# Issuing the five 32-row mixing products of the second layer in two bundles

## The chip, the cores and the metric

The kernel runs on one NeuronCore of a Trainium2 chip. The metric is the device time of one execution in microseconds; lower is better. The engines are TensorE (PE in the profile; PEld are its weight loads), VectorE (DVE), ScalarE (ACT) and GpSimd (POOL), with SyncE (SP) for DMA.

## The reference

Two layers over B = 32 sequences of L = 64 tokens with C = 256 channels. Layer 1 is cross-attention of x over context and x, with a norm and an MLP. Layer 2 is an RWKV-like block. The part that matters here is the start of layer 2:

```
xa  = layernorm(x);  sx = shift(xa) - xa
t   = tanh((xa + sx * maa_x) @ maa_w1)        # [B, L, 5, 32]
m_f = t[:, :, f] @ maa_w2[f]                  # five products, 32 -> 256
x_f = xa + sx * (maa_f + m_f)                 # f = 0 w, 1 k, 2 v, 3 r, 4 g
w = time_decay + tanh(x_0 @ decay_w1) @ decay_w2
k = x_1 @ Wk.T;  v = x_2 @ Wv.T;  r = x_3 @ Wr.T;  g = silu(x_4 @ Wg.T)
```

Then comes a scan over time with an 8 x 8 state a head, a group norm, the output projection, and a gated feed-forward part.

## The kernel before

**Tiling.** Eight groups of four sequences, 256 tokens each (T = 256, two halves of 128 channels, H = 2). All is kept channel-major, so a product of 256 channels out is two matmuls of 128 x 256 into the two halves of one PSUM bank. In float32 the trace shows each of them as two instructions: a mixing product is four matmul records, a 256 x 256 projection eight.

**Staging.** The work is software-pipelined over groups. Each engine has its own function `both(g0, g1, g2)`, called ten times: g0 is the group in attention and MLP (first layer), g1 the group in the mixing, projections and scan of the second layer, g2 the group in its closing part. Eight of the ten calls hold a g1. The order on each engine is written out by hand, and the engines meet by counting semaphores. TensorE's `both` (lines 604 to 654) begins with the projections of g0 and with `maa(g1)`, and then has a loop of n = 0 to 10. In each step it issues `scores(n, g0)` first, then what else belongs there: `proj("k")` at 3, `proj("r")` at 4, then `mix(MIX_ORDER[n], g1)` for n < 5, then `v_proj` at 0, `w_out(g2)` at 1, `proj("v")` at 2, `decay1` at 5, `turn_probs(n - 3)` from 3 on, `turn_xc(g2)` at 5.

**The mixing products.** MIX_ORDER is (2, 1, 3, 0, 4): v, k, r, w, g. Products 0 to 3 read 32 rows each of `th` and `maa_w2` on partitions 32 f to 32 f + 31, so each uses its own row group of the array. Product 4 has tiles of its own, `thg` and `maa_w2g`, on partitions 0 to 31. Scores of step n use the row group n mod 4 (L404, and the mask row, L406).

**Banks.** A list gives the use of each PSUM bank in turn; `room` waits until the use before has been freed, `taken` until this use has been. The three that matter:

```
["xa", "mix1", "mix0", "r", "vr0", "vr3", "vr6"],
["maa", "mix3", "k", "decay1", "vc", "vr1", "vr4", "vr7"],
["mix2", "v", "mix4", "decay2", "bonus", "vr2", "vr5", "yc", "var", "rstd"],
```

So mix 4 needs v freed (by VectorE's `v_low`, L1076, in its step 3, behind `row_max(3)` and ScalarE's `v_high`), and r needs mix 0 freed.

**The other engines.** VectorE takes each mixing product in step n with `mix_m(MIX_ORDER[n])` (L1070), behind `row_max(n)` (L967) and `reciprocals(n - 1)`. In step 0 it goes on with `gated(g2)` (L1147, L1151), whose result z is what `w_out` (L340) waits for in step 1. GpSimd adds xa in step n (L893), which releases the projection. ScalarE makes `th` and `thg` (L723, L724) and the exponentials of the scores (L688).

Of the kernel before, what the change touches and what calls it, by code (L numbers as in the profile page):

```python
# [17 lines left out]
B, L, C = 32, 64, 256  # L18
# [4 lines left out]
MAA = 5  # L23
DM, DD = 32, 64
# [29 lines left out]
def build(nc, io):  # L54
# [5 lines left out]
    with ExitStack() as ctx:  # L60
        def sb(name, shape, dt=f32):
            return ctx.enter_context(nc.sbuf_tensor(name, shape, dt))
# [12 lines left out]
        w2 = sb("w2", [P, FC, C])  # L75
        maa_w1 = sb("maa_w1", [P, H, MAA * DM])
        maa_w2 = sb("maa_w2", [P, C])
        maa_w2g = sb("maa_w2g", [DM, C])
        decay_w1 = sb("decay_w1", [P, H, DD])
        decay_w2 = sb("decay_w2", [DD, C])  # L80
        wr, wk, wv, wo, fwk, fwv = (sb(n, [P, H, C]) for n in ("wr", "wk", "wv", "wo", "fwk", "fwv"))
# [59 lines left out]
        sx = sb("sx", [P, H, GB, L])  # L141

        g_wide = xc[:, :, :, :].rearrange("p h b l -> p (h b l)")[:, 0:TT * C].rearrange("p (t c) -> p t c", t=TT)
        th, thg = sb("th", [P, T]), sb("thg", [DM, T])

        mixed_g = sb("mixed_g", [P, H, T])
        mixed = [kv[:, S - MAA + MIX_ORDER.index(f), :, :].rearrange("p (h b) l -> p h (b l)", h=H)
# [27 lines left out]
        def psum(use):  # L175
            return bank[BANK_OF[use][0]]
# [136 lines left out]
        def _(pe):  # L313
# [162 lines left out]
            def maa(g):  # L476
                pe.wait_ge(xx_done, g + 1)
                room(pe, "maa", g)
                for k in range(H):
                    mm(psum("maa")[:, 0:T], maa_w1[:, k, 0:P], xx[:, k, :], start=k == 0, stop=k == H - 1)  # L480
                for k in range(H):
                    last = mm(psum("maa")[0:DM, T:2 * T], maa_w1[:, k, P:P + DM], xx[:, k, :],
                              start=k == 0, stop=k == H - 1)
                filled(last, "maa")

            def mix(f, g):
                if f == MIX_ORDER[0]:
                    taken(pe, "maa", g)
                room(pe, f"mix{f}", g)
                for h in range(H):  # L490
                    if f < 4:
                        w, x = maa_w2[32 * f:32 * f + 32, h * P:(h + 1) * P], th[32 * f:32 * f + 32, :]
                    else:
                        w, x = maa_w2g[:, h * P:(h + 1) * P], thg[:, :]
                    last = mm(psum(f"mix{f}")[:, h * T:(h + 1) * T], w, x, start=True, stop=True)  # L495
                filled(last, f"mix{f}")

            def decay1(g):
                pe.wait_ge(mixed_done, g * MAA + MIX_ORDER.index(0) + 1)
# [104 lines left out]
            def both(g0, g1, g2):  # L604

                a, b, c = (g is not None for g in (g0, g1, g2))
                if a:
                    q_proj(g0)
                    k_proj(0, g0)
                    k_proj(1, g0)  # L610
                if b: turn_xa(g1)
                if a: v_proj(0, g0); v_proj(1, g0, [0])
                if c: turn_rstd(g2)
                if b:
                    if first(g1):
                        pe.wait_ge(l1_w, 16 * len(L1_LOADS))
                        pe.wait_ge(l1_const, L1_CONST)
                    maa(g1)
                for n in range(NS + 3):
                    if a and n < NS: scores(n, g0)  # L620
                    if b and n == 3: proj("k", 1, wk, g1)
                    if b and n == 4: proj("r", 3, wr, g1)
                    if b and n < MAA: mix(MIX_ORDER[n], g1)
                    if a and n == 0: v_proj(1, g0, [1])
                    if c and n == 1: w_out(g2)
                    if b and n == 2: proj("v", 2, wv, g1)
                    if b and n == 5: decay1(g1)
                    if a and n >= 3: turn_probs(n - 3, g0)
                    if c and n == 5: turn_xc(g2)
                    if b and n == 6: decay2(g1)  # L630
                    if b and n == 7: v_centred(g1)
                    if a and n == R + 3: attend(0, g0)
                    if c and n == 7: ffn_key(g2)
                    if b and n == 8: bonus_sum(g1); v_rep(0, g1)
                    if b and n == 9: v_rep(1, g1); v_rep(2, g1)
                    if b and n == 10: v_rep(3, g1)
                    if c and n == 10: ffn_recept(g2)
                if a: attend(1, g0)
                if b: v_rep(4, g1)
                if a: out_proj(g0)  # L640
                if b: v_rep(5, g1)
                if c: ffn_value(g2)
                if b: v_rep(6, g1); v_rep(7, g1)
                if a: turn_norm(g0)
                if b: gate_proj(g1)
                if a: mlp_up(0, g0); mlp_up(1, g0)
                if b: y_sum(0, g1)
                if a: mlp_up(2, g0); mlp_up(3, g0)
                if b: y_sum(1, g1)
                if a: mlp_down(0, g0, range(FC // 2))  # L650
                if b: y_centred(g1)
                if a: mlp_down(0, g0, range(FC // 2, FC))
                if b: variance(g1)
                if a: mlp_down(1, g0)
# [12 lines left out]
        def _(act):  # L667
# [53 lines left out]
            def maa_tanh(g):  # L721
                full(act, "maa", g)
                fn(th[:, :], psum("maa")[:, 0:T], ACT.Tanh)  # L723
                freed(fn(thg[:, :], psum("maa")[0:DM, T:2 * T], ACT.Tanh), "maa")  # L724

            def decay_tanh(g):
                full(act, "decay1", g)
# [611 lines left out]
```

## Time and profile before

| | us |
|---|---|
| median of 3 runs | 800.64 |
| lowest to highest | 798.13 to 802.95 |
| span of the profiled execution | 805.8 |

| engine | busy us | share of the span |
|---|---|---|
| PE | 694.1 | 86% |
| PEld | 526.9 | 65% |
| DVE | 487.9 | 61% |
| ACT | 290.0 | 36% |
| POOL | 298.8 | 37% |

The profile is of one execution. Its own device time is not given beside its span; the span alone is longer than the three timed runs. A busy TensorE is not one at its peak, since matmuls overlap and their ends are modelled; the starts are what one reads. The mean granted TensorE clock over the span was 0.831 of full speed. A matmul record of 256 columns lasts 374 ns at full clock and 0.63 us at half.

### The profile page before, as it was taken

Reading aid. Unit: us, or ns where it says so; the run is one execution under the profiler, and the core shown is the slowest. Engines: PE = TensorE matmul, PEld = TensorE weight load, DVE = VectorE, ACT = ScalarE, POOL = GpSimd, SP = SyncE. Lnnn points to the kernel's source line nnn. Section 1 sums busy time; section 2 is a strip of 40 time slices with the busy share of each in tenths; the row PEclk is TensorE's granted clock in tenths of the full one; section 3 lists DMA queues with packets and bytes.
Section 4 is the critical chain, followed back from the end, with each engine's and each line's share of the span. In section 5 each row is a group of like instructions: output and inputs, shape, how many; then the busy total and the mean of one; then the engine's idle time right before and its main releaser. Section 6 shows DMA issues by size and latency. Waiting matters only on the chain.

```text
span 805.8 us, 11874 instructions
## 1 busy us (share of the span) xinstructions
PE 694.1 (86%) x4304; PEld 526.9 (65%) x4304; DVE 487.9 (61%) x949; ACT 290.0 (36%) x896; POOL 298.8 (37%) x244
## 2 busy tenths in 40 slices
PE   4969996999979987999979997999799997777544
PEld 4758764877768765776768776876587676545223
DVE  3334338566866687554876569566866469535832
ACT  3543332434533553332533452435243342202001
POOL 1420247124740565033740365135722255121700
PEclk9679668989989998956889878999998678959756
DMA  8310001000010000100010000100010000000000
GB/s 311 129 40 7 2 1 40 1 1 1 1 34 26 0 0 16 43 0 0 0 27 32 0 0 0 59 1 2 1 33 1 0 2 1 14 0 1 13 1 13
DMA packets 11577, 17.23 MB, mean 21 GB/s; under 512 B 1712, under 2 KB 7952, under 8 KB 11408
## 3 DMA queue, kind: packets, MB, share of 16 engines
q1 hardware_dynamic: 10960, 16.30, 6.2%
q8 instruction: 22, 0.36, 0.2%
q10 hardware_dynamic: 576, 0.42, 0.2%
q14 instruction: 19, 0.16, 0.1%
HBM read 14.61 MB, written 2.10 MB: 21 GB/s over the span
## 4 chain that ended last, share of the span: by engine, by line
PE 66%; DVE 23%; issue 7%; POOL 1%; ACT 1%; DMA 1%; DVEq 0%; ACTq 0%; POOLq 0%
PE bank L321 11%; PE bank L404 9%; PE bank L466 6%; PE bank L495 5%; PE bank L340 5%; DVE kv L1105 5%; PE bank L416 4%; PE bank L455 3%; DVE kv L1101 3%; PE bank L331 2%; DVE prob L998 2%; PE bank L376 2%; PE bank L349 2%; PE bank L406 2%; PE bank L430 2%
## 5 line engine op out<-in xcount | busy, mean ns | idle before, releaser
L688 ACT ACTIVATE prob<-bank,nmax 128x128 f32<-128x128 f32 x256 | 90.6, 366 | 131.9 <-DVE nmax L967 131.9
L908 POOL TENSOR_TENSOR kv<-r,kv 128x512 f32<-128x512 f32 x64 | 101.5, 1601 | 53.5 <-DVE kv L1105 53.5
L893 POOL TENSOR_TENSOR kv<-kv,xa 128x512 f32<-128x512 f32 x32 | 39.0, 1218 | 174.2 <-DVE kv L1070 174.2
L1105 DVE TENSOR_TENSOR_SCAN kv<-w_sh,kv 128x512 f32<-128x512 f32 x64 | 96.9, 1514 | 2.2
L404 PE MATMUL bank<-k_T,q_T 32*128 32x128 f32 x512 | 89.0, 322 | 0.9 <-ACT prob L688 0.8
L404 PEld LDWEIGHTS bank<-k_T,q_T 32*128 32x128 f32 x512 | 74.9, 221 | 20.6 <-issue 17.7
L868 POOL TENSOR_TENSOR prob<-prob,rden 128x512 f32<-128x512 f32 x64 | 68.5, 1075 | 49.6 <-DVE rden L972 49.6
L967 DVE TENSOR_REDUCE nmax<-bank 128x4 f32<-128x512 f32 x64 | 44.1, 689 | 66.4 <-PE bank L406 65.7
L466 PE MATMUL bank<-w,prob_T 128*128 128x256 f32 x256 | 60.2, 384 | 0.0
L466 PEld LDWEIGHTS bank<-w,prob_T 128*128 128x128 f32 x256 | 47.5, 190 | 14.7 <-issue 9.2
L881 POOL TENSOR_TENSOR rstd_ln<-vare,power 128x2 f32<-128x2 f32 x16 | 11.2, 699 | 121.2 <-DVE vare L1034 121.1
L688 ACT ACTIVATION_READ_ACCUMULATOR prob<-bank,nmax 128x1 f32 x256 | 51.9, 203 | 0.0
L531 PE MATMUL bank<-v_hi,rep 128*128 128x512 f32 x64 | 34.5, 539 | 17.5 <-DVE kv L1101 17.5
L416 PE MATMUL bank<-ident,prob 128*128 128x128 f32 x256 | 48.5, 322 | 0.3 <-DVE prob_T L976 0.3
L416 PEld LDWEIGHTS bank<-ident,prob 128*128 128x128 f32 x256 | 33.8, 162 | 21.8 <-issue 17.3
L1070 DVE SCALAR_TENSOR_TENSOR kv<-bank,cols,sx 128x256 f32<-128x256 f32 x64 | 27.7, 474 | 27.1 <-PE bank L495 27.0
L495 PE MATMUL bank<-th,maa_w 32*128 32x256 f32 x128 | 42.0, 479 | 0.7 <-ACT thg L724 0.7
L1101 DVE TENSOR_TENSOR kv<-k,bank 128x504 f32<-128x504 f32 x64 | 42.6, 665 | 0.0
L716 ACT ACTIVATE prob_T<-bank,b 128x256 f32<-128x256 f32 x64 | 26.9, 472 | 25.7 <-PE bank L455 25.5
L340 PE MATMUL bank<-wo,z 128*128 128x256 f32 x64 | 27.7, 609 | 6.0 <-DVE z L1151 6.0
L976 DVE COPY prob_T<-bank 128x512 f32<-128x512 f32 x32 | 21.8, 680 | 17.1 <-PE bank L416 17.0
L321 PE MATMUL bank<-xk,fwk 128*128 128x256 f32 x64 | 22.1, 504 | 10.8 <-DVE xr L1060 10.8
(189 smaller groups left out, 1472.2 us busy)
## 6 DMA issues: line engine op xcount, KB each, us to landing
h_T<-in_h_T SPq DMA_DIRECT2D x8, 512.0 KB, 4.9
x_tok<-in_x SPq DMA_DIRECT2D x8, 256.0 KB, 4.3
out<-o SPq DMA_DIRECT2D x8, 256.0 KB, 2.2
mask_i<-in_mask SPq DMA_DIRECT2D x8, 128.0 KB, 4.4
w<-in_w SPq DMA_DIRECT2D x1, 1024.0 KB, 9.0
kv<-in_rep SPq DMA_DIRECT2D x1, 512.0 KB, 8.2
rows<-in_rows ACTq DMA_DIRECT2D x1, 384.0 KB, 4.9
kv<-in_q_w SPq DMA_DIRECT2D x1, 256.0 KB, 2.9
```

The source lines that it names most:

```text
L321: last = mm(psum(use)[:, m * T:(m + 1) * T], w[:, k, m * P:(m + 1) * P], x[:, k, :], start=k == 0, stop=k == H - 1)
L340: last = mm(psum(use)[:, t * C:(t + 1) * C], x[:, k, t * P:(t + 1) * P], w[:, k, :], start=k == 0, stop=k == H - 1)
L404: mm(out[:, j * P:(j + 1) * P], q_T[32 * r:32 * r + 32, h, b, :, :], k_T[32 * r:32 * r + 32, h, b, :], start=j == 0, stop=False, skip_grou ...
L416: last = nc.tensor.transpose(psum(f"p{n}")[:, j * P:(j + 1) * P], prob[:, n % 4, j, :], ident[:, :])
L466: last = mm(psum(f"mlp{t}")[:, 0:C], hid[:, k, t * P:(t + 1) * P], w2[:, k, :], start=k == 0, stop=k == FC - 1)
L495: last = mm(psum(f"mix{f}")[:, h * T:(h + 1) * T], w, x, start=True, stop=True)
L688: last = fn(prob[:, n % 4, j, :], psum(f"s{n}")[:, j * P:(j + 1) * P], ACT.Exp, bias=nmax[:, n, j:j + 1], accum_out=den[:, n, j:j + 1])
L868: tt(p, p, rden[:, n, :].unsqueeze(2).broadcast_to([P, 4, KEYS]), mult).then_inc(prob_done, 1)
L908: tt(states, r1[:, :, :, :].rearrange("p h b l -> p (h b) l"), states, mult).then_inc(rs_done, 1)
L967: nc.vector.tensor_reduce(nmax[:, n, :], psum(f"s{n}")[:, :].rearrange("p (j k) -> p j k", j=4), AX.X, amax, negate=True).then_inc(nmax_do ...
L1101: freed(tt(kv[:, t, :, 1:L], k1[:, :, :, 0:L - 1].rearrange("p h b l -> p (h b) l"), psum(f"vr{t}")[:, :].rearrange("p (a l) -> p a l", l= ...
L1105: nc.vector.tensor_tensor_scan(states, w_sh[:, :, :, :].rearrange("p h b l -> p (h b l)"), states, 0.0, mult, add).then_inc(state_done, 1)
```

## The change

The five products keep their order of use, their banks and their sizes. TensorE issues mix 2, 1 and 3 together in step 0 and mix 0 and 4 together in step 3, the halves outside and the products inside, so that neighbours in the queue use different row groups and banks. `thg` and `maa_w2g` move from partitions 0 to 31 to partitions 32 to 63 of tiles twice as high, so that mix 4 does not share a row group with mix 0, and the columns of `maa` that feed `thg` are written to partitions 32 to 63 of the bank. Nothing else moves on any engine.

```diff
-        maa_w2g = sb("maa_w2g", [DM, C])
+        maa_w2g = sb("maa_w2g", [2 * DM, C])[DM:2 * DM, :]
...
-        th, thg = sb("th", [P, T]), sb("thg", [DM, T])
+        th, thg = sb("th", [P, T]), sb("thg", [2 * DM, T])[DM:2 * DM, :]
...
-                    last = mm(psum("maa")[0:DM, T:2 * T], maa_w1[:, k, P:P + DM], xx[:, k, :],
+                    last = mm(psum("maa")[DM:2 * DM, T:2 * T], maa_w1[:, k, P:P + DM], xx[:, k, :],
...
-            def mix(f, g):
-                if f == MIX_ORDER[0]:
+            def mix_together(fs, g):
+                for f in fs:
+                    room(pe, f"mix{f}", g)
+                for h in range(H):
+                    for f in fs:
+                        if f < 4:
+                            w, x = maa_w2[32 * f:32 * f + 32, h * P:(h + 1) * P], th[32 * f:32 * f + 32, :]
+                        else:
+                            w, x = maa_w2g[:, h * P:(h + 1) * P], thg
+                        last = mm(psum(f"mix{f}")[:, h * T:(h + 1) * T], w, x, start=True, stop=True)
+                        if h == H - 1:
+                            filled(last, f"mix{f}")
+
+            def mixes(n, g):
+                if n == 0:
                     taken(pe, "maa", g)
...
+                    mix_together(MIX_ORDER[0:3], g)
+                if n == 3:
+                    mix_together(MIX_ORDER[3:5], g)
...
-                    if b and n < MAA: mix(MIX_ORDER[n], g1)
+                    if b: mixes(n, g1)
...
-                freed(fn(thg[:, :], psum("maa")[0:DM, T:2 * T], ACT.Tanh), "maa")
+                freed(fn(thg, psum("maa")[DM:2 * DM, T:2 * T], ACT.Tanh), "maa")
```

## Rows read from the trace of the kernel before

**Rows 1.** The page: the span, and the shares of the chain that ended last.
```profile
span 805.8 us, 11874 instructions
...
PE 66%; DVE 23%; issue 7%; POOL 1%; ACT 1%; DMA 1%; DVEq 0%; ACTq 0%; POOLq 0%
```

**Rows 2.** Busy us by engine in two stretches; behind them PEclk, DMA share, GB/s.
```profile
255.20:285.80 30.60, 30.40 (x171) 22.05 (x171) 21.26 (x49) 14.33 (x65) 14.61 (x14) 1.00 0.00 0
...
345.50:372.90 27.40, 27.40 (x76) 18.86 (x74) 11.19 (x28) 7.82 (x35) 7.50 (x8) 0.50 0.00 0
```

**Rows 3.** TensorE's timeline (start us, us, what), steps 1 to 4 of the fastest pass.
```profile
262.49 1.99 PE L340 MATMUL bank<-wo,z 128*128 128x256 f32 x8 [0.20 <-DVE z L1151]
...
265.07 0.48 PE L495 MATMUL bank<-th,maa_w 32*128 32x256 f32 x1
265.18 0.38 PE L404 MATMUL bank<-k_T,q_T 32*128 32x128 f32 x2
...
265.40 0.38 PE L406 MATMUL bank<-mask,ones 1*128 1x512 bf16 x1
...
266.13 1.99 PE L321 MATMUL bank<-kv,wv 128*128 128x256 f32 x8
...
269.05 0.38 PE L406 MATMUL bank<-mask,ones 1*128 1x512 bf16 x1
269.35 1.99 PE L321 MATMUL bank<-kv,wk 128*128 128x256 f32 x8
271.28 1.13 PE L495 MATMUL bank<-th,maa_w 32*128 32x256 f32 x4
...
276.15 1.13 PE L495 MATMUL bank<-thg,maa_w2g 32*128 32x256 f32 x4
277.20 0.66 PE L416 MATMUL bank<-ident,prob 128*128 128x128 f32 x4
```

**Rows 4.** Half clock, steps 2 and 3; last, all mix 4: ns min/median/max.
```profile
352.71 0.63 PE L406 MATMUL bank<-mask,ones 1*128 1x512 bf16 x1
...
354.08 3.78 PE L321 MATMUL bank<-kv,wv 128*128 128x256 f32 x8
...
359.66 0.63 PE L406 MATMUL bank<-mask,ones 1*128 1x512 bf16 x1
360.22 3.78 PE L321 MATMUL bank<-kv,wk 128*128 128x256 f32 x8
...
L495 PE MATMUL bank<-thg,maa_w2g x32: 374/374/541, 106.8 to 731.5; 32*128 32x256 f32 x32
```

**Rows 5.** TensorE's timeline of the last pass, which has no scores.
```profile
710.56 2.08 PE L495 MATMUL bank<-th,maa_w 32*128 32x256 f32 x8 [0.73 <-ACT thg L724]
...
719.54 2.07 PE L495 MATMUL bank<-th,maa_w 32*128 32x256 f32 x4
721.54 3.44 PE L321 MATMUL bank<-kv,wv 128*128 128x256 f32 x8
...
728.82 1.96 PE L321 MATMUL bank<-kv,wr 128*128 128x256 f32 x8 [1.06 <-DVE kv L1070]
```

**Rows 6.** TensorE's timeline: first pass, and attention's column-tiled products.
```profile
88.73 0.79 PE L495 MATMUL bank<-th,maa_w 32*128 32x256 f32 x2
88.94 0.63 PE L404 MATMUL bank<-k_T,q_T 32*128 32x128 f32 x2
...
296.81 1.10 PE L430 MATMUL bank<-prob_T,v_z 128*32 128x64 f32 x64
```

**Rows 7.** Timelines: z and w_out of the second pass; VectorE, fastest pass, step 3.
```profile
175.91 0.69 DVE L1151 TENSOR_TENSOR z<-z,gate 128x512 f32<-128x512 f32 x1
177.67 3.78 PE L340 MATMUL bank<-wo,z 128*128 128x256 f32 x8
...
269.46 0.69 DVE L967 TENSOR_REDUCE nmax<-bank 128x4 f32<-128x512 f32 x1 [0.83 <-PE bank L406]
...
270.15 0.66 DVE L1076 TENSOR_TENSOR v_lo<-bank,v_hi 128x512 fp32r<-128x512 f32 x1
```

More of the change, by code:

```diff
@@ L481, in maa @@
                 for k in range(H):
-                    last = mm(psum("maa")[0:DM, T:2 * T], maa_w1[:, k, P:P + DM], xx[:, k, :],
+                    last = mm(psum("maa")[DM:2 * DM, T:2 * T], maa_w1[:, k, P:P + DM], xx[:, k, :],
                               start=k == 0, stop=k == H - 1)
                 filled(last, "maa")
-            def mix(f, g):
-                if f == MIX_ORDER[0]:
-                    taken(pe, "maa", g)
[L489 to L496, printed above, removed]
+            def mix_together(fs, g):
[12 more added lines that the diff above has]
+                if n == 0:
+                    taken(pe, "maa", g)
+                    mix_together(MIX_ORDER[0:3], g)
+                if n == 3:
+                    mix_together(MIX_ORDER[3:5], g)
             def decay1(g):
```

## The prediction

> **What bounds the kernel now.** I read four views, in this order. First the page: its span and its shares of the chain of work that ended last. TensorE carries 66% of that chain and VectorE 23%, so TensorE time on the path is what pays [rows 1]. Second, busy time by stretch, laid over the mixing part of each pass. I call "pass" one call of `both` that holds a group of the second layer; there are eight, and the stretch from the `maa` product to the centring of v holds the steps n = 0 to 6 and all five mixing products. The same 171 matmuls take 30.6 us in the fastest pass, at a granted clock of 1.00, and TensorE is busy in 30.40 of them; the stretch is full. [...] Third, TensorE's timeline in the fastest pass, which is where the reader sees what each mixing product costs and what follows it [rows 3], then the same steps at half clock [rows 4]. Fourth, the places that show products on different row groups next to each other [rows 5, 6], and VectorE's rows for what the new order will wait on [rows 7].
>
> **How a mixing product's price is read.** What counts is how much earlier the next full-height product would start without it, so I take differences of starts.
>
> Step 4 (mix 4). It starts at 276.15 and the transposes behind it at 277.20: 1.05 us [rows 3]. All eight passes ran this one at full clock: the 32 matmuls of mix 4 have a median of 374 ns (a half-clock one takes 0.63 us), and the distance is 1.05 to 1.11 in all of them [rows 3, 4]. After the change nothing stands there: 8 x 1.06 = 8.5 us removed.
>
> Step 2 (mix 3). It does not cost its whole length today, because it runs beside the scores: its first matmul starts at 265.07 and two score products start at 265.18, the mask product at 265.40 [rows 3]. The price is the distance from the mask product to the v projection, 266.13 - 265.40 = 0.73, less the same distance in step 3 where no mixing product lies between, 269.35 - 269.05 = 0.30: 0.43 us at full clock. At half clock it is (354.08 - 352.71) - (360.22 - 359.66) = 1.37 - 0.56 = 0.81 [rows 4]. Four passes ran it at full clock, three at half, and in the last pass, which has no scores, it costs its whole 2.00 (719.54 to 721.54) [rows 5]. Sum: 4 x 0.43 + 3 x 0.81 + 2.00 = 6.15 us.
>
> Step 1 (mix 1). It is as long as mix 4, but behind it `w_out` waits for z: 0.20 us of idle, released by VectorE, at 262.49 [rows 3]. z comes from VectorE's gating after mix 2, which does not move. So taking mix 1 away from step 1 gives nothing there; TensorE only waits longer, some 1.2 us instead of 0.2. Where the clock was low there is something: z ended at 175.91 + 0.69 = 176.60 and `w_out` started at 177.67 [rows 7], where 0.14 us after z is usual (the spacing in the fastest pass), so 0.93 us; the same reading gives 0.35 and 0.06 in two other passes and zero in the rest (this is the first and largest of the three). The first pass runs mix 1 beside the next scores [rows 6] and the last beside mix 2 [rows 5]. Sum: 1.34 us.
>
> **What is added.** Step 0 now holds mix 2, mix 1 and mix 3, twelve matmuls on three row groups and three banks, and step 3 holds mix 0 and mix 4, eight on two. Does a second row group cost time? The last pass shows it: with no scores between them, mix 2 and mix 1 already ran as eight matmuls in 2.08 us, and the four of mix 3 took 2.07 at the same clock [rows 5]. Two cost as much as one. For three, the nearest row is the first pass, where two mixing products, the last of mix 1 and the first of mix 3, start together at 88.73 and scores of a third row group at 88.94 while they run [rows 6]. Column groups go further. The k projection's eight matmuls of 256 columns span 1.99 us, 0.23 apart ((1.99 - 0.374) / 7) [rows 3]; 64 of 64 columns, one after the other, would take 64 x 0.058 = 3.7 us, and 64 on four column groups took 1.10 [rows 6]. So the bounds for the second and third product of a step are 0 and their full streaming time, 4 x 0.23 = 0.92 us each at full clock. I take 0, plus some 0.03 for their staggered starts: nearly all rows stand there. The place of mix 2 matters most, since z hangs on it. In the new order its last matmul is the tenth of twelve; side by side that costs it nothing, in single file it would come 6 x 0.23 = 1.4 us late.
>
> [...] The rows show the first matmul of mix 3 starting before score products that stand ahead of it in the program [rows 3]. [...]
>
> **New waits.** Step 3 asks for room in the bank of v before mix 4, so TensorE now waits for `v_low`. In the fastest pass that subtraction runs from 270.15 to 270.81 and mix 0 starts at 271.28 [rows 3, 7]: 0.47 us to spare. It follows row_max(3), which follows scores(3), so it moves with TensorE and the margin stays; at half clock the k projection between them is twice as long. I price the wait at 0, with an upper bound of 0.66 (one whole such subtraction) a pass, 5 us in all, since behind the waiting mix 0 the whole queue would stand. Mix 1 and mix 3 need banks that VectorE and ScalarE free before mix 2 can start anyway. VectorE, ScalarE and GpSimd keep their order, so early products only sit full in their banks; `thg` on partitions 32 to 63 and the `maa` output below it keep their sizes. Mix 4's matmuls last 374 ns at full clock on partitions 0 to 31 and those of other row groups the same within the modelled ends (1.13 us for four in either case, [rows 3]), so I take 0 here, and 0.1 us a pass in either direction as the bound. The larger tiles change no transfer's bytes.
>
> **What is late next.** Step 4's and step 2's gains pass on as long as TensorE leads. In the last pass they do not all: the r projection waits 1.06 us for VectorE's mix 0 to leave its bank [rows 5]; following that pass, v starts 2.0 earlier, k and mix 0 1.3, and the decay product 2.3, against the 3.1 that the terms hold. I take 0.8 off. In all: 8.5 + 6.15 + 1.34 - 0.8 = 15.2 us. The profiled execution has a span of 805.8, already 5.2 above the median of the runs (800.64; 798.13 to 802.95), so what lies around the span can't be read and I scale: 790.6 / 805.8 x 800.64 = 785.5. I say 786.
>
> **Rivals.** (a) Only step 4 pays. If step 2's gain runs into VectorE's statistics, or if the new wait on `v_low` eats it, 8.5 us stay: 797.3, scaled 792. Against it: VectorE waits 0.83 us for the mask product of step 3 [rows 7], more than the 0.43 to be passed on.
>
> (b) The clock gets worse; this one ends slower. Place: `w_out` in step 1, where TensorE will idle about 1 us longer. For it: in the pass of [rows 4] the clock fell to 0.50 at 345.5, just ahead of this point, after a step of thin products, and stayed low for 27.4 us [rows 2]. A stretch as long costs half its length, 13.7 us. One more leaves 15.2 - 13.7: 799. Two more cost 27.4 and decide: 818.0, scaled 813. Against it: the work behind it gets denser, as thin 32-row products leave steps 2 and 4. [...]
>
> (c) The clock gets better, by the same denser steps. One low stretch of 27.4 us fewer gives 13.7 more: 776.9, scaled 772.
>
> (d) Three row groups don't run side by side (the change doesn't do what it says). Mix 2 ends 1.4 late and z with it, step 3 grows by 0.92, steps 2 and 4 give 0.43 and 1.06: +0.8 a pass, 6.6 in all at full clock, scaled 807. Against it: [rows 5, 6].
>
> **How the numbers follow.** Forecast (780 to 790) 0.63; (a) 0.13; (b) with one stretch 0.08, with two 0.05; (c) 0.08; (d) 0.03. Half a per cent, 4.0 us, is about what a measurement of this kernel tells from no change. Faster by more than that: forecast, (a), (c), 0.84. Within it: (b) with one, 0.08. Slower: (b) with two and (d), 0.08. The range reaches down towards (c) and up over (a) to (b) with one stretch: 776 to 800, and leaves out 0.16.
>
> **What would show it.** TensorE's timeline of a fast pass should have twelve matmuls in step 0 from the first mix 2 to the v projection in about the 1.05 us of today, eight in step 3 in 1.05 to 1.10, none in steps 1, 2 and 4; the wait before `w_out` grows from 0.20 to about 1.2; no wait on `v_low`; the 30.6 us stretch becomes 29.1. Twelve matmuls in over 2 us would prove (d), a TensorE wait ended by `v_low` (a), and more low-clock time in the stretches (b). The forecast is wrong if the stretches shrink and the span does not.

## The result: 767.93 us, faster than the whole range

The changed kernel has a median of 767.93 us over four runs (764.45 to 771.12). The kernel before, timed on the same chip, had 801.63 (798.13 to 802.95). The ratio is 0.965, with a 95% interval of 0.958 to 0.972. I had said 786, range 776 to 800: the direction was right, the gain was 33.7 us instead of 15, and its source was not the one I forecast. The ratios here and below compare the faster executions of each kernel, because some executions run over 1.5% longer at a lower granted clock (`b_two`: 804.52 us at 0.834, 773.20 at 0.870), while the medians given beside them are over all runs.

The page of the kernel after (span; granted TensorE clock in 40 slices of the span; shares of the chain that ended last):

```profile
span 762.6 us, 11886 instructions
...
PEclk9678998999989998999989998999989998869755
...
PE 62%; DVE 27%; issue 8%; ACT 1%; POOL 1%; DMA 1%; DVEq 0%; ACTq 0%; POOLq 0%
```

The clock row of the kernel before:

```profile
PEclk9679668989989998956889878999998678959756
```

The 5s and 6s in the middle of the row before (slices 5 and 6, 18 and 19, 32) are gone. VectorE's share of the chain rose from 23% to 27% as TensorE's fell [rows 1]. The mean granted clock of the two executions (the view by core, kernel before first):

```profile
die 0 (median of its cores): 805.8 us, clock 0.831
```

```profile
die 0 (median of its cores): 762.6 us, clock 0.888
```

The clock shows two levels: of the 4028 stretches of 0.2 us of the execution before, 2636 read 1.00 and 1333 read 0.50, and of the 3813 after, 2933 and 833. The few others lie at the steps between the two. So time at the low level is 2 x (1 - mean) x span: 272 us before, 171 after. That is 101 us less at half speed, worth up to 50 us of matmul work, an estimate: half of it, if the work there takes twice as long. It is not the luck of one execution: the four runs after had clocks of 0.880 to 0.888, and the 25 runs of the kernel before that were timed beside the experiments 0.827 to 0.855. The profiled execution after took 764.45 us, 1.85 around its span. It is the fastest of the four, while the profiled one before, with a span of 805.8, was longer than any timed run of its kernel, so the two spans differ by 43.2 us and the medians by 33.7; what follows takes the 43.2 apart.

**Where it went, by stretch.** Busy time by engine from each pass's `maa` product to the centring of v (in turn: window, its length, PE, PEld, DVE, ACT and POOL busy with instruction counts, PEclk, DMA share, GB/s). Kernel after, passes 1, 2, 3 and 8 of eight, then the sum over all eight; the last line is the same sum over what lies between these stretches:

```profile
80.80:105.80 25.00, 24.98 (x157) 18.39 (x158) 14.37 (x33) 15.00 (x66) 14.44 (x13) 1.00 0.00 1
154.60:184.00 29.40, 28.23 (x169) 20.56 (x170) 21.29 (x48) 13.42 (x61) 13.76 (x13) 1.00 0.00 1
239.10:270.00 30.90, 29.87 (x170) 21.64 (x171) 21.30 (x48) 13.46 (x61) 13.80 (x13) 0.94 0.00 0
...
664.60:689.50 24.90, 19.74 (x73) 13.07 (x73) 11.91 (x27) 2.93 (x6) 7.02 (x7) 0.69 0.00 1
sum 231.90, PE 220.44 PEld 158.98 DVE 154.65 ACT 98.80 POOL 104.37; mean PE 27.56 PEld 19.87 DVE 19.33 ACT 12.35 POOL 13.05
...
sum 449.90, PE 351.47 PEld 278.92 DVE 305.50 ACT 153.72 POOL 172.88; mean PE 43.93 PEld 34.86 DVE 38.19 ACT 19.21 POOL 21.61
```

Kernel before, passes 1 and 4, and the same two sums:

```profile
80.90:121.10 40.20, 40.20 (x159) 28.39 (x159) 14.71 (x34) 15.46 (x66) 14.62 (x13) 0.65 0.00 1
...
339.40:385.20 45.80, 45.80 (x170) 31.78 (x171) 22.47 (x51) 15.46 (x66) 15.60 (x14) 0.64 0.00 0
...
sum 292.00, PE 286.33 PEld 201.05 DVE 158.86 ACT 107.27 POOL 112.90; mean PE 35.79 PEld 25.13 DVE 19.86 ACT 13.41 POOL 14.11
...
sum 432.90, PE 347.08 PEld 275.18 DVE 298.11 ACT 146.93 POOL 168.89; mean PE 43.39 PEld 34.40 DVE 37.26 ACT 18.37 POOL 21.11
```

The mixing stretches shrink by 60.1 us and the rest grows by 17.0: together the 43.2 between the two spans. Read by pass, with the time at half clock in brackets (kernels before and after):

| pass | before, us | after, us |
|---|---|---|
| 1 | 40.2 (28.0) | 25.0 (0.0) |
| 2 | 34.2 (8.0) | 29.4 (0.0) |
| 3 | 30.6 (0.0) | 30.9 (3.4) |
| 4 | 45.8 (32.7) | 29.4 (0.0) |
| 5 | 36.3 (12.2) | 30.9 (3.4) |
| 6 | 33.9 (6.8) | 30.7 (3.4) |
| 7 | 42.5 (25.6) | 30.7 (3.4) |
| 8 | 28.5 (18.7) | 24.9 (15.5) |

Half-clock time in these stretches falls from 132 to 29 us. Half of the 103 us is 51.5, if all of TensorE's work there is twice as long at half clock, as the eight matmuls of `w_out` nearly were, 3.78 against 1.99 us. By this estimate 86% of the 60.1 is clock, and 8.6 us is what the new order saved at a given clock.

**The new order itself.** TensorE's timeline of the second pass, kernel after, at full clock throughout (start, us, what; in brackets the idle time before and what ended it):

```profile
154.64 1.13 PE L480 MATMUL bank<-bonus,maa_w 128*128 128x256 f32 x4 [0.48 <-DVE bonus L1068]
...
157.68 0.38 PE L406 MATMUL bank<-mask,ones 1*128 1x512 bf16 x1
157.89 1.14 PE L495 MATMUL bank<-th,maa_w 32*128 32x256 f32 x12
158.96 0.50 PE L386 MATMUL bank<-qkv_hi,h_hi 128*128 128x256 f32 x2
...
162.37 1.99 PE L340 MATMUL bank<-wo,z 128*128 128x256 f32 x8 [1.13 <-DVE z L1159]
...
165.29 0.38 PE L406 MATMUL bank<-mask,ones 1*128 1x512 bf16 x1
165.59 1.99 PE L321 MATMUL bank<-kv,wv 128*128 128x256 f32 x8
...
168.82 1.99 PE L321 MATMUL bank<-kv,wk 128*128 128x256 f32 x8
170.74 0.48 PE L495 MATMUL bank<-th,maa_w 32*128 32x256 f32 x1
170.75 0.48 PE L495 MATMUL bank<-thg,maa_w2g 32*128 32x256 f32 x1
...
188.51 2.02 PE L321 MATMUL bank<-xk,fwk 128*128 128x256 f32 x4 [1.91 <-DVE xr L1068]
```

Twelve matmuls on three row groups take 1.14 us. The v projection follows the mask product by 0.30. `w_out` waits 1.13 for z. The two products of step 3 start together, at 170.74 and 170.75. Its last line is `ffn_key`, 33.87 us after `maa`; in the fastest pass before, the same distance was 34.25. So a full-clock pass is only 0.38 us shorter, although its mixing stretch is 1.2 shorter. Two of VectorE's rows of that pass say how the rest was lost (kernel after):

```profile
169.62 0.66 DVE L1084 TENSOR_TENSOR v_lo<-bank,v_hi 128x512 fp32r<-128x512 f32 x1
...
179.61 1.00 DVE L1053 COPY xc<-edge 128x8 f32 x1 [1.38 <-PE bank L349]
```

and GpSimd's timeline of the same pass:

```profile
179.31 1.27 POOL L865 TENSOR_TENSOR x<-x_tok,rows 128x512 f32<-128x512 f32 x1
```

`v_lo` ends 0.46 us before the step-3 bundle starts, so there is no new wait. The 128x8 copy `xc`, on which `ffn_key` depends, now begins while GpSimd's `residual_mlp` runs and ends with it. In the fastest pass before, the copy stood at 281.32 and took 0.18 us, and that addition began at 281.39, just behind it. By tile (ns min/median/max, from when to when), kernel after:

```profile
L1053 DVE COPY xc<-edge x8: 174/1017/1125, 179.6 to 742.9; 128x8 f32 x4, 128x8 f32<-128x8 f32 x4
```

and before:

```profile
L1045 DVE COPY xc<-edge x8: 174/176/575, 198.5 to 787.9; 128x8 f32 x4, 128x8 f32<-128x8 f32 x4
```

Six passes pay some 0.83 us each, 5.0 of the 17.0 given back. The new order itself is thus worth about 8.6 - 5.0 = 3.6 us, an estimate. A whole pass, from one `maa` to the next, agrees that it is little: the third pass before took 84.21 us with 6.8 us at half clock, the second and the fourth after 84.44 and 84.38 with 10.2. The other 12 lie behind the centring. TensorE arrives there earlier, and meets VectorE. Its waits for `xr` in passes 2 to 7, in which the slow copy shows as well (us in total, times, longest), kernel before and then after:

```profile
PE bank L321 <- DVE xr L1060: 4.0, 3, 1.9
```

```profile
PE bank L321 <- DVE xr L1068: 11.3, 6, 1.9
```

Half-clock time is not less behind the centring than it was, about 140 us in either kernel. These 12 us were not taken apart further.

**The 0.34 us of step 0.** The first mixing matmul now starts 3.25 us after `maa` instead of 2.91. ScalarE's rows give a part (kernel before, then after):

```profile
257.60 0.36 ACT L724 ACTIVATE thg<-bank 32x256 f32<-32x256 f32 x1
```

```profile
157.18 0.37 ACT L732 ACTIVATE thg<-bank 32x256 f32<-32x256 f32 x1
```

`thg` ends 2.79 us after `maa` before and 2.91 after, so 0.12 us. The other 0.2 is a longer distance from the end of `thg` to the first matmul, 0.13 and then 0.34. `b_two` below, which issues one product in step 0, has 0.14 there. `l_early_empty`, which computes one product but first waits for the banks of three, has 0.34. So it goes with the waits for banks at the head of the bundle, and not with the multiplying.

### The profile page after: what moved, and what is told of

It reads as the page before. It is cut to its first block, busy times and chain, and to the rows that moved or that the text cites. A ratio compares the mean times of both kernels' runs of the same rounds, so it can differ in the third digit from the quotient of the medians.

```text
span 762.6 us, 11886 instructions
## 1 busy us (share of the span) xinstructions
PE 632.7 (83%) x4304; PEld 488.7 (64%) x4304; DVE 489.8 (64%) x949; ACT 288.3 (38%) x896; POOL 294.3 (39%) x244
## 4 chain that ended last, share of the span: by engine, by line
PE 62%; DVE 27%; issue 8%; ACT 1%; POOL 1%; DMA 1%; DVEq 0%; ACTq 0%; POOLq 0%
PE bank L321 10%; PE bank L404 7%; PE bank L466 7%; PE bank L455 6%; PE bank L340 4%; DVE kv L1113 4%; PE bank L416 4%; DVE kv L1109 3%; DVE prob L1006 2%; PE bank L331 2%; PE bank L376 2%; PE bank L495 2%; PE bank L349 2%; PE bank L548 2%; DVE ruk L1094 2%
## 5 line engine op out<-in xcount | busy, mean ns | idle before, releaser
L916 POOL TENSOR_TENSOR kv<-r,kv 128x512 f32<-128x512 f32 x64 | 98.9, 1559 | 54.0 <-DVE kv L1113 54.0
L1113 DVE TENSOR_TENSOR_SCAN kv<-w_sh,kv 128x512 f32<-128x512 f32 x64 | 99.2, 1550 | 2.2
L404 PE MATMUL bank<-k_T,q_T 32*128 32x128 f32 x512 | 78.0, 295 | 0.9 <-ACT prob L696 0.8
L404 PEld LDWEIGHTS bank<-k_T,q_T 32*128 32x128 f32 x512 | 65.4, 197 | 18.3 <-issue 15.0
L416 PE MATMUL bank<-ident,prob 128*128 128x128 f32 x256 | 43.1, 295 | 1.6 <-ACT prob_T L704 1.3
L416 PEld LDWEIGHTS bank<-ident,prob 128*128 128x128 f32 x256 | 31.4, 150 | 18.3 <-issue 14.1
L321 PE MATMUL bank<-xk,fwk 128*128 128x256 f32 x64 | 28.1, 616 | 17.7 <-DVE xr L1068 17.7
L340 PE MATMUL bank<-wo,z 128*128 128x256 f32 x64 | 26.0, 577 | 11.6 <-DVE z L1159 11.6
L321 PEld LDWEIGHTS bank<-xk,fwk 128*128 128x128 f32 x64 | 19.4, 317 | 23.6 <-DVE xr L1068 11.2
```

What stands on the lines that cost most here:

```text
L321: last = mm(psum(use)[:, m * T:(m + 1) * T], w[:, k, m * P:(m + 1) * P], x[:, k, :], start=k == 0, stop=k == H - 1)
L340: last = mm(psum(use)[:, t * C:(t + 1) * C], x[:, k, t * P:(t + 1) * P], w[:, k, :], start=k == 0, stop=k == H - 1)
L404: mm(out[:, j * P:(j + 1) * P], q_T[32 * r:32 * r + 32, h, b, :, :], k_T[32 * r:32 * r + 32, h, b, :], start=j == 0, stop=False, skip_grou ...
L416: last = nc.tensor.transpose(psum(f"p{n}")[:, j * P:(j + 1) * P], prob[:, n % 4, j, :], ident[:, :])
L916: tt(states, r1[:, :, :, :].rearrange("p h b l -> p (h b) l"), states, mult).then_inc(rs_done, 1)
L1113: nc.vector.tensor_tensor_scan(states, w_sh[:, :, :, :].rearrange("p h b l -> p (h b l)"), states, 0.0, mult, add).then_inc(state_done, 1)
```

## Experiments: which part holds the clock up

The first theory was thin time: a 32-row product alone on the array is time in which TensorE does little, and such time lets the clock fall. Its rivals: early readiness (waits fall elsewhere), and the order itself. Each ratio below is against the kernel before on the same chip, with its 95% interval.

**One bundle without the other.** `a_three` keeps the bundle of step 0:

```diff
-                if n == 3:
-                    mix_together(MIX_ORDER[3:5], g)
+                if n == 3 or n == 4:
+                    mix_together(MIX_ORDER[n:n + 1], g)
```

> Only the first bundle: mix 2, 1 and 3 together in step 0, mix 0 at step 3 and mix 4 at step 4 as before. Theory (thin time): TensorE's clock falls because too much of its time between w_out and the r projection goes into products that use 32 of 128 rows; the bundle takes two of them away, step 4 keeps one. Low-clock time between that of the two kernels, some 200 to 230 us in place of 274 and 173, clock 0.855 to 0.875, ratio to before 0.975 to 0.985. Rival (step 0 alone decides, because the clock fell at w_out and a bundle there keeps it up): the whole gain is here, ratio 0.965 to 0.97. Rival (the clock was luck): ratio 0.99, clock 0.83.

Measured: 777.36 us (773.47 to 779.28), ratio 0.972 (0.965 to 0.979); profiled clock 0.860, which makes 218 us at half clock. Clock and half-clock time are as the theory had them, the time lies between it and the first rival.

`b_two` keeps the bundle of step 3:

```diff
-                    mix_together(MIX_ORDER[0:3], g)
+                if n < 3:
+                    mix_together(MIX_ORDER[n:n + 1], g)
```

> Only the second bundle: mix 2, 1, 3 one a step in steps 0 to 2, mix 0 and 4 together in step 3. Theory (thin time): one thin product of 1.06 us less at step 4; the clock still falls at w_out in most passes, low-clock time 230 to 260 us, ratio 0.98 to 0.99. Rival (step 0 alone decides): no gain from the clock, ratio 0.995. Direct part at full clock, by the passes compared: 1.2 us a pass at most, of which 0.8 is lost again to VectorE.

Measured: 781.65 us, with runs from 773.2 to 804.52, ratio 0.975 (0.965 to 0.984), below what the theory and its rival had. By the middle values each bundle alone brings most of the gain. That the first is not all of it is fairly sure: its four runs lie above the four of `c_thin_back` (767.31 to 770.44), which has both bundles and was timed beside it. For `b_two` the runs spread too far to tell. Its profiled execution is the one of 804.52 us, clock 0.834; the other four had 0.857 to 0.870. So this is what one execution shows, and no reason for the medians: three passes have half-clock stretches of 27.3 us that begin 1.7 to 1.9 us before `w_out`, within 0.1 us of the start of the thin product that stands alone in step 1. In the kernel before, the clock fell ahead of `w_out` in three passes (2.7, 1.5 and 0.8 us), for 6.8, 27.3 and 17.1 us, and in a fourth 0.3 us ahead, for 3.4. Where the bundle of step 0 is in place (`after`, `a_three`), the clock is low for at most 0.14 us between the bundle and `w_out` in passes 2 to 7. Yet `a_three` has a stretch of 13.7 us as well, beginning within `w_out`.

**Thin time put back.** Extra products whose results nobody reads, in steps 1, 2 and 4 of the kernel after: `c_thin_back` with 32 rows, `d_full_back` with 128 (that kernel has `THIN = False`):

```diff
+            def filler(n, g, g2):
+                use, gu, f = {1: ("wo", g2, 1), 2: ("v", g, 3), 4: ("decay1", g, 4)}[n]
...
+                room(pe, use, gu)
+                for h in range(H):
+                    if THIN and f < 4:
+                        w, x = maa_w2[32 * f:32 * f + 32, h * P:(h + 1) * P], th[32 * f:32 * f + 32, :]
+                    elif THIN:
+                        w, x = maa_w2g[:, h * P:(h + 1) * P], thg
+                    else:
+                        w, x = maa_w2[:, h * P:(h + 1) * P], th[:, :]
+                    mm(psum(use)[:, h * T:(h + 1) * T], w, x, start=True, stop=True)
...
                     if b: mixes(n, g1)
+                    if b and n in (1, 2, 4): filler(n, g1, g2)
```

> The changed kernel with the thin time put back: the 32-row products of mix 1, 3 and 4 are issued a second time in steps 1, 2 and 4 (four matmuls each), into banks whose next product overwrites them; nothing reads them. All results and all waits are those of the changed kernel. Theory (thin time): the clock comes down to 0.83 to 0.85 and the time goes back to 0.985 to 1.0 of before. Rival (what counts is when products are ready and how TensorE's waits lie, not what it does meanwhile): clock stays at 0.88, time grows only by what the fillers take at steps 2 and 4, at most 8 x 1.5 = 12 us, ratio 0.965 to 0.98.

> The same as c_thin_back with fillers of the same number and width that use all 128 rows. Theory (thin time): rows in use are what holds the clock, so it stays at 0.88 or above and the time is that of the changed kernel plus at most 12 us, ratio 0.965 to 0.98, clearly below c_thin_back. Rival (any busy time in these steps costs the clock alike): the same time and clock as c_thin_back.

Measured: `c_thin_back` 768.46 us, 0.962 (0.955 to 0.968), clock 0.876; `d_full_back` 767.80, 0.962 (0.955 to 0.968), clock 0.889. With the thin products back in steps 1, 2 and 4, the kernel is as fast as without them. This brought down two things at once: the thin-time theory, since the clock did not go back to 0.831; and my sum, since 8 x 1.06 us of matmuls in step 4, and the others, cost nothing measurable when they are put back. In `d_full_back`, in passes 3 to 5, `ffn_key` comes 35.4 to 35.5 us after `maa`, against 33.9 in the full-clock passes after, so the fillers do delay the chain to there. The whole time is the same even so. The two fillers were expected to differ in time and did not. They do differ in clock, in all four runs of each: 0.876 to 0.878 with 32 rows, 0.884 to 0.889 with 128. In the mixing stretches of passes 2 to 7 the profiled executions have 24 us at half clock with the 32-row fillers and 1 with the 128-row ones; the kernel after has 14.

**Only the height changed.** `e_full_height` is the kernel before, in its old order, with the mixing products over all 128 rows:

```diff
-                    if f < 4:
-                        w, x = maa_w2[32 * f:32 * f + 32, h * P:(h + 1) * P], th[32 * f:32 * f + 32, :]
-                    else:
-                        w, x = maa_w2g[:, h * P:(h + 1) * P], thg[:, :]
+                    w, x = maa_w2[:, h * P:(h + 1) * P], th[:, :]
```

> The kernel before, its order and places untouched, with each mixing product read over all 128 rows of th and maa_w2 (so it sums the four mixing terms, and the values differ from the reference). Same number of matmuls, same columns; none of them can run beside the scores now. Theory (work in the array: what holds the clock is how much of the array is at work over a stretch, and the change puts more of it ahead of w_out): clock 0.87 to 0.90 and ratio to before 0.96 to 0.975, as the changed kernel, without any product moved. Rival (early readiness: VectorE and GpSimd starting sooner is what counts): clock 0.83, and since the overlap with the scores is lost at steps 0 and 2, ratio 1.00 to 1.01.

Measured: 763.70 us (759.61 to 767.75), ratio 0.959 (0.948 to 0.971), clock 0.880. The four runs had clocks of 0.875 to 0.901, seven of the kernel before on that chip 0.827 to 0.855. No product is bundled, none is moved, and the whole gain is there. Its first mixing product, in step 0, takes the time that four matmuls took with 32 rows (TensorE's timeline):

```profile
162.79 1.13 PE L492 MATMUL bank<-th,maa_w 128*128 128x256 f32 x4
```

and its mixing stretches (busy by engine, second pass and the sum of eight) run almost wholly at full clock, 23 us at half in place of 132:

```profile
159.50:190.40 30.90, 30.59 (x171) 22.94 (x171) 21.43 (x49) 14.18 (x65) 14.50 (x14) 1.00 0.00 1
...
sum 242.80, PE 238.11 PEld 177.10 DVE 157.21 ACT 103.85 POOL 109.64; mean PE 29.76 PEld 22.14 DVE 19.65 ACT 12.98 POOL 13.70
```

30.9 us is no shorter than the 30.6 of the fastest pass before [rows 2]. The sum is 49 us shorter than before's 292.0 for as many instructions in the same order: that is the clock. No other run isolates it as well. Two things change with the height, though, and no run varies them alone: the products no longer run beside the scores (the one of step 2 starts at 170.53, 0.31 us behind the mask product, where the 32-row one started 0.33 ahead of it [rows 3]), and their numbers differ.

**Early readiness without the work.** `l_early_empty` has the order, banks and semaphores of the kernel after, but of each bundle only the first product is computed; the others are one-row products into the same banks:

```diff
                     for f in fs:
+                        if f != fs[0]:
+                            continue
...
+                for f in fs[1:]:
+                    row = 32 * (f if f < 4 else 1)
+                    for j in range(4):
+                        last = mm(psum(f"mix{f}")[:, j * P:(j + 1) * P], ones[row:row + 1, :], ones[row:row + 1, :],
+                                  start=True, stop=True)
+                    filled(last, f"mix{f}")
```

> The changed kernel's order and readiness with the array work taken out of the bundles: in step 0 only mix 2 is computed, in step 3 only mix 0; the banks of mix 1, 3 and 4 are filled by one-row bf16 products (four of 128 columns each, so the mixing terms of k, r and g are 1 and the values differ from the reference). VectorE and everything behind it find their banks full as early as in the changed kernel, or a little earlier. Theory (work in the array ahead of w_out holds the clock): low-clock time back up to 230 to 270 us, clock 0.83 to 0.85, ratio to before 0.985 to 1.0. Rival (early readiness or the shape of the waits): clock 0.88, ratio 0.96.

Measured: 781.84 us (773.47 to 799.60), ratio 0.973 (0.967 to 0.980), between theory and rival. The profiled execution is the one of 799.60 us, clock 0.830; the other three had 0.847 to 0.858, against 0.880 to 0.888 after and 0.830 to 0.845 for the kernel before on that chip. The fourth pass and the sum of the mixing stretches in it:

```profile
337.10:375.40 38.30, 37.74 (x171) 26.81 (x171) 21.32 (x48) 13.81 (x61) 13.81 (x13) 0.73 0.00 0
...
sum 276.40, PE 265.92 PEld 189.10 DVE 158.16 ACT 103.72 POOL 108.08; mean PE 33.24 PEld 23.64 DVE 19.77 ACT 12.97 POOL 13.51
```

```profile
344.83 3.78 PE L340 MATMUL bank<-wo,z 128*128 128x256 f32 x8 [0.55 <-DVE z L1167]
```

By the medians 14 of the 33.7 us are lost, by the ratios a quarter (against 0.965) to a third (against the 0.959 of `n_product_outer`, timed beside it), though every consumer finds its product as early as in the kernel after. The line of its timeline shows `w_out` at half clock again. So early readiness alone does not hold the clock where the bundles held it; the multiplying is at least a good part of that. Most of the gain in time stays all the same, and no run says by what. The execution also gives a second reading of what the new order is worth without a better clock: with 270 us at half clock, against 273 before, its span is 797.7 instead of 805.8.

**The loop order in a bundle.** `n_product_outer`:

```diff
-                for h in range(H):
-                    for f in fs:
+                for f in fs:
+                    for h in range(H):
```

> The changed kernel with the loops of a bundle turned: each product's four matmuls together, mix 2, then 1, then 3 (products outside, halves inside). Theory (row groups run side by side whatever the order, as mix 2 and 1 of the last pass did in the kernel before): twelve matmuls in 1.1 to 1.2 us as now, ratio 0.96 to 0.97. Rival (neighbours in the queue must alternate): the bundle takes 2 us or more and z comes later, ratio 0.975 or above.

Measured: 766.38 us (763.71 to 774.32), 0.959 (0.952 to 0.966), clock 0.886. Four matmuls of one row group, then four of the next, still run side by side (its timeline):

```profile
158.30 1.15 PE L495 MATMUL bank<-th,maa_w 32*128 32x256 f32 x12
```

## Experiments: what the kernel after still loses

**The copy beside GpSimd.** `i_residual3` issues `residual_mlp` two steps earlier on GpSimd:

```diff
-                    if a and n == 5: residual_mlp(g0, par)
+                    if a and n == 3: residual_mlp(g0, par)
```

> The changed kernel with GpSimd's residual_mlp at its step 3 in place of 5. In the changed kernel VectorE's small copy into xc runs beside that instruction in six passes and takes 1.00 to 1.12 us in place of 0.17, at the head of the chain that leads to ffn_key. Theory (a collision takes back 0.83 us a pass): the copy is back at 0.17 to 0.2, ffn_key starts 0.8 earlier, ratio 0.959 to 0.962. Rival (it is hidden behind the scan): 0.965.

Measured: 750.72 us (748.92 to 754.37), 0.945 (0.935 to 0.954), clock 0.895. The copy, by tile:

```profile
L1053 DVE COPY xc<-edge x8: 174/175/177, 180.8 to 730.7; 128x8 f32 x4, 128x8 f32<-128x8 f32 x4
```

The overlap is gone and centring to `ffn_key` is back from 4.47 to 3.64 us. The gain over the kernel after is 17 us, three times the 6 x 0.83 that the copy explains. Between the two profiled executions it is 12.2 us, with 158 us at half clock instead of 171, worth up to 7: there, copy and clock together make it up.

**z first.** `g_z_first` puts VectorE's gating ahead of its first mixing addition:

```diff
-                    if b and n < MAA: mix_m(MIX_ORDER[n], g1)
                     if c and n == 0: gated(g2)
+                    if b and n < MAA: mix_m(MIX_ORDER[n], g1)
```

> The changed kernel with VectorE's gating of z ahead of its mix 2 in step 0, so that w_out waits less: z ends some 1.1 us earlier (mix 2 takes 0.9, and the second gating instruction, 1.27 us beside GpSimd's addition and 0.41 without, no longer runs beside it). Theory (waits on VectorE are what is left in a full-clock pass): up to 1.1 us in each of six passes, ratio to before 0.957 to 0.96. Rival (the next wait takes it, as it took step 4's): 0.965.

Measured: 741.87 us (741.64 to 748.25), 0.933 (0.925 to 0.942), clock 0.872. VectorE's timeline of the second pass, kernel after and then `g_z_first`:

```profile
159.03 0.88 DVE L1078 SCALAR_TENSOR_TENSOR kv<-bank,cols,sx 128x256 f32<-128x256 f32 x2 [0.25 <-PE bank L495]
159.82 1.59 DVE L1155 TENSOR_SCALAR z<-z,gn_half 128x256 f32<-128x256 f32 x2
161.54 0.69 DVE L1159 TENSOR_TENSOR z<-z,gate 128x512 f32<-128x512 f32 x1
```

```profile
160.19 0.73 DVE L1155 TENSOR_SCALAR z<-z,gn_half 128x256 f32<-128x256 f32 x2
161.05 0.69 DVE L1159 TENSOR_TENSOR z<-z,gate 128x512 f32<-128x512 f32 x1
161.66 0.87 DVE L1078 SCALAR_TENSOR_TENSOR kv<-bank,cols,sx 128x256 f32<-128x256 f32 x2
```

The gating pair drops from 1.59 to 0.73 us because GpSimd's addition no longer runs beside it, and `w_out` follows the mask product without a wait (TensorE's timeline of `g_z_first`):

```profile
162.35 0.38 PE L406 MATMUL bank<-mask,ones 1*128 1x512 bf16 x1
162.66 1.56 PE L340 MATMUL bank<-wo,z 128*128 128x256 f32 x6
```

Mixing bundle to `w_out` is 3.27 us instead of 4.48. Of the 26 us gained by the medians, 16.3 lie between the two profiled executions, and the traces name most of those. `w_out` comes 1.0 to 1.2 us earlier in each of passes 2 to 7, 6.6 together, and 3.2 earlier in the last. The half-clock stretches of 3.4 us at `w_out` in four passes are gone, and `ffn_key` comes another 6.5 earlier for it. The mean clock is no higher (0.872, 0.878 to 0.885 in the other runs): half-clock time stands behind the centring instead. The other 10 us were not traced.

**Filling the wait.** `h_fill_wait` leaves z late and puts one unread 128-row product into the wait:

```diff
+            def filler(g2):
+                if g2 is None:
+                    return
+                room(pe, "wo", g2)
+                for h in range(H):
+                    mm(psum("wo")[:, h * T:(h + 1) * T], maa_w2[:, h * P:(h + 1) * P], th[:, :], start=True, stop=True)
...
+                    if b and n == 1: filler(g2)
```

> The changed kernel with four full-height matmuls (as those of d_full_back, overwritten by w_out) in step 1 alone, where TensorE waits about 1.1 us for z anyway. They cost no time on the path. Theory (work in the array): the short falls of the clock at w_out, 3.3 us in four of eight passes of the changed kernel, go away; low-clock time below 165 us and ratio 0.955 to 0.963. Rival (early readiness): no change from the changed kernel, 0.965.

Measured: 753.09 us (750.08 to 754.14), 0.946 (0.937 to 0.955), clock 0.886. It adds work, shortens nothing, and is 14.8 us faster: the 3.4 us at half clock that began at `w_out` in four passes of the kernel after are gone, which brings `ffn_key` 6.9 us forward in sum. The rest of its gain was not taken apart. Low-clock time over the whole span stayed at 171 us; it was expected below 165.

**Together.** `k_z_res` has the edits of `g_z_first` and `i_residual3`; `j_all` has the filler of `h_fill_wait` as well.

> g_z_first and i_residual3 together: VectorE gates z before its mix 2, and GpSimd's residual_mlp stands in its step 3. Both remove a wait of the full-clock pass, 1.2 us and 0.83 us, in different steps. Theory (additive): 2.0 us less a pass than the changed kernel over six passes, with the clock as it is, ratio to before 0.92 to 0.93. Rival (one takes the other's, since VectorE is late in both): 0.933, as g_z_first alone.

> k_z_res with the filler of h_fill_wait: four full-height matmuls ahead of w_out in step 1. With z early there is no wait left to hide them, so they stand on the path: up to 0.9 us in six passes. Theory: they cost more than the clock gives back, 3 to 5 us above k_z_res, ratio 0.925 to 0.935. Rival (the clock still gains): below k_z_res.

Measured: `k_z_res` 734.06 us (732.38 to 734.57), ratio 0.917 (0.913 to 0.920), clock 0.893, the fastest version; `j_all` 746.08 (736.87 to 748.34), 0.930 (0.924 to 0.935), clock 0.878. With z early there is no wait to fill and the filler stands on the path: bundle to `w_out` is 4.25 us instead of 3.28. It costs 12 us where 3 to 5 were expected, with 181 us at half clock instead of 157. TensorE's waits left in `k_z_res` (who waits, for whom: us, times, longest):

```profile
PE bank L349 <- DVE prob L1006: 24.0, 8, 3.4
...
PE bank L321 <- DVE xr L1068: 13.8, 7, 3.7
...
PE bank L340 <- DVE z L1159: 2.3, 1, 2.3
```

Only one wait for z is left, in one pass; `xr` behind the centring is what a next change would look at.

## Why the prediction was wrong, step by step

**The bound, and what a pass does at full clock: right.** Step 4 was to give 1.06 us; the r projection to the decay product went from 4.87 to 3.66, 1.21. Step 2 was to give 0.43; `w_out` to the v projection went from 3.64 to 3.22, 0.42. Step 1 was to give nothing, with the wait for z growing from 0.20 to about 1.2; it grew to 1.13. Twelve matmuls were to take what four take; 1.14 against 1.13 us. The wait on `v_low` was to have 0.47 us to spare; it has 0.46. The 30.6 us stretch became 29.4, not 29.1: step 0 starts its mixing products 3.25 us after `maa` instead of 2.91. I had taken the moves to other partitions at 0, with 0.1 as the bound; `thg` ends 0.12 later. The rest, some 0.2 that goes with the waits for three banks ahead of the first product, stood in no term. Rivals (a) and (d) are out. So is (b) as the sum of things, but its place was right: in four passes the clock fell within 0.3 us of `w_out`, for 3.4 us each, and `h_fill_wait` shows that the wait there mattered.

That a second row group costs no time was read off the last pass [rows 5], and the third off the first pass [rows 6]. All three places ran at half clock in the kernel before (busy time by engine, PEclk third from the end):

```profile
710.56:712.64 2.08, 2.08 (x8) 1.21 (x8) 0.00 (x0) 0.00 (x0) 0.00 (x0) 0.50 0.00 0
719.54:721.61 2.07, 2.07 (x6) 1.23 (x5) 0.69 (x1) 0.00 (x0) 0.00 (x0) 0.50 0.00 0
88.73:89.52 0.79, 0.79 (x9) 0.77 (x7) 0.08 (x1) 0.79 (x7) 0.00 (x0) 0.50 0.00 0
```

So the eight matmuls of two products took what the four of one took at the same clock. The 3.7 us for 64 matmuls of 64 columns in single file was an estimate by proportion: the rows have 0.23 us from one to the next at 256 columns and some 0.13 at 128, (0.66 - 0.27) / 3 for the transposes [rows 3], and none at 64.

**"Step 4's and step 2's gains pass on as long as TensorE leads": wrong.** This is the step that failed first. A full-clock pass is 0.38 us shorter by `ffn_key`, not 1.5. I subtracted time from TensorE and did not carry the new alignment into the other queues: `xc` fell onto `residual_mlp` and took 1.0 us instead of 0.17. `c_thin_back` shows the size: with most of the removed time put back, nothing is lost. The 15.2 us of the sum were some 4.

**The clock: taken as unchanged, and so left out of the sum.** This is the step that put the result outside the range. Rival (c) was given 0.08 and one stretch, 13.7 us. Half-clock time fell by 101 us of the span and by 103 in the mixing stretches, worth 51.5, of which 12 to 17 came back behind the centring. The rows to see it were on my table: [rows 2] shows a half-clock stretch that costs as much as the whole sum, and I knew that it followed a thin product. I weighed that evidence only as a threat, (b). Rival (c) had the direction, and that is in part luck: its reason was that thin products leave steps 2 and 4, and `c_thin_back` put them back without losing the time. What the runs show in its place is in `e_full_height` and the two fillers: more multiplying in as many products holds the clock. Why the bundles, which multiply no more than before, hold it too is shown only in part. The two errors have opposite signs: as a sum of fast-pass differences the forecast was too high by 11.6 us (15.2 against 3.6); as a forecast of the clock it was too low by the 51.5 us, less the 12 that came back. Together they make the 28 us between the 15.2 of the sum and the 43.2 of the two spans.

**Activity and the clock.** `e_full_height` shows that the clock is held with more multiplying on the array: 0.831 to 0.880 for 128 rows instead of 32, with as many instructions in the same order. A busy TensorE does not hold the clock by itself: in [rows 2] it was busy in all 27.40 of 27.4 us and stayed at 0.50. In that stretch TensorE was not idle, so it says nothing of idle time; read with the height of the products in mind, it would have spoken for (c).

**Open.** What exactly sets the clock. The amount of multiplying alone is not the whole: `l_early_empty` multiplies less than the kernel before and is still 20 us faster (781.84 against 801.46). Not tested either is whether the height acts by itself or because the full-height products did not run beside the scores. Also open are the spread of `b_two` and `l_early_empty` from run to run (31 and 26 us), the 12 us behind the centring, and 10 of the 26 us of `g_z_first`.

## What to carry to other kernels

Before summing saved microseconds, see at which clock each pass runs and what stands ahead of each fall; in this kernel, whose chain TensorE led with 66%, one half-clock stretch of 27.4 us costs some 13.7 by estimate (half its length), more than the 3.6 that the new order was worth. A product of few rows that stands alone is a place to look: bundle it with others on free row groups, or give it full height, and compare the two (here the clock went from 0.831 to 0.888 and to 0.880). When one engine's work moves, lay the other engines' timelines over the new positions, since a tiny instruction on the path can become six times as long beside a neighbour, as the 128x8 copy did (1017 ns against 175).

## What the runs showed of the hardware

- Three row groups run side by side at no extra time: twelve fp32 matmuls of 32x256 in 1.14 us against 1.13 for four, and in 1.15 when a product's four stand one after the other in the program. A row group's matmul started beside, and even ahead of, an earlier-issued one of another group: mix 3's first at 265.07, two score products that stand ahead of it in the program at 265.18 [rows 3].
- A 128x8 VectorE copy took 1017 ns (median) beside a GpSimd addition of 128x512 and 175 ns apart from it. Two gating instructions took 1.59 us beside one and 0.73 apart. In these rows VectorE's instructions are the longer ones beside GpSimd's; by what the one holds up the other was not shown. Of the two edits that removed an overlap, the times of the instructions themselves explain 5.0 us (`i_residual3`) and, with the shorter wait, about 10 (`g_z_first`).
- Added matmuls made this kernel faster: 767.93 to 753.09 us with 28 unread ones that lie in a wait (`h_fill_wait`). Where there was no wait, the same 28 cost 12 us (`j_all`).
- Four matmuls of 32 or of 128 rows take the same 1.13 us at full clock, while the clock over the whole kernel was 0.831 with the one and 0.880 with the other.
